# Weighing the four key tiles of a head group in one step of the TensorE program

## The diff under test

A group's weighing is left out in the steps of its first three query tiles; in the step of the fourth, all four key tiles are weighed one after the other.

```diff
                 b, s = divmod(T, STEPS)
                 i = s % NT
-                if i == 0:
+                if i < NT - 1:
                     return
                 pe.wait_ge(mask_done, T + 1)
-                weigh(b, s // NT, i - 1)
-                if i == NT - 1:
-                    weigh(b, s // NT, i)
+                for j in range(NT):
+                    weigh(b, s // NT, j)
```

## The program it belongs to

```python
qkv = x @ Wqkv                       # q, k, v: 16 heads of 16; rope on q and k
dist = idx[None, :] - idx[:, None]
allowed = (dist <= 0) & (dist >= -(w - 1))          # w = 128
scores = jnp.einsum('bhqd,bhkd->bhqk', q, k) / jnp.sqrt(jnp.float32(d))
scores = jnp.where(allowed[None, None], scores, -jnp.inf)
weights = jax.nn.softmax(scores, axis=-1)
out = jnp.einsum('bhqk,bhkd->bhqd', weights, v)     # the weighing
x = _layernorm(x + out.transpose(0, 2, 1, 3).reshape(Bx, Tx, C) @ Wout)
h = jax.nn.silu(_tlin(x, w1_w, w1_s)) * _tlin(x, w2_w, w2_s)
h = jax.nn.gelu(_tlin(h, h1_w, h1_s), approximate=False)
h = jax.nn.gelu(_tlin(h, h2_w, h2_s), approximate=False)
x = _layernorm(x + _tlin(h, w3_w, w3_s))
```

## Where the time went without the edit

| what | before |
|---|---|
| median of three runs | 1311.42 us |
| the profiled execution, and its span | 1305.13 us, 1303.3 us |
| TensorE busy (matmul) | 1247.2 us, 96% |
| VectorE, ScalarE, GpSimd busy | 801.5, 646.5, 535.3 us |
| TensorE's share of the chain that ended last | 88% |
| of that, the weighing (line 789) | 4% |
| the weighing: records, first and last start | 1024, 43.0 to 803.9 us |

### One profiled run, no edit

How to read it: one execution, slowest core, us unless ns; L and a number is a source line. 1 busy time by engine, 2 the same in 40 slices (tenths; PEclk the granted TensorE clock), 3 DMA queues, 4 the chain that set the end, 5 groups by cost and what they waited for, 6 DMA issues and landing times.

```text
span 1303.3 us, 21529 instructions
## 1 busy us (share of the span) xinstructions
PE 1247.2 (96%) x7140; PEld 988.3 (76%) x7140; DVE 801.5 (61%) x1498; ACT 646.5 (50%) x1857; POOL 535.3 (41%) x549
## 2 busy tenths in 40 slices
PE   5678999999999999999999999999999999999997
PEld 3445768777777777777777777788888888888886
DVE  5778745764765774775684672417767557557554
ACT  3665654643554564455364462247484373364332
POOL 2553765442452353353254571228734204204201
PEclk8768999999999999999999999999999999999999
DMA  5874599588578579579669977788895674674521
GB/s 142 249 204 97 158 304 314 186 254 272 192 209 296 192 205 307 173 208 300 214 183 311 316 281 250 282 290 309 280 407 169 207 275 157 205 272 159 178 97 49
DMA packets 111134, 298.32 MB, mean 229 GB/s; under 512 B 13552, under 2 KB 22384, under 8 KB 110896
## 3 DMA queue, kind: packets, MB, share of 16 engines
q1 hardware_dynamic: 110736, 296.55, 69.4%
q10 hardware_dynamic: 288, 0.39, 0.1%
HBM read 206.72 MB, written 81.00 MB: 221 GB/s over the span
## 4 chain that ended last, share of the span: by engine, by line
PE 88%; DMA 3%; POOL 3%; SPq 2%; ACT 2%; DVE 1%; issue 1%; ACTq 0%; DVEq 0%; POOLq 0%
PE bank L852 39%; PE bank L985 23%; PE bank L919 7%; PE bank L776 5%; PE bank L789 4%; PE bank L762 4%; PE bank L687 3%; PE bank L707 2%; PE bank L696 1%; POOL ring_lo L1604 1%; DMA ring_raw<-in_wffn 1%; DMA qk_d<-qk_lo 1%; PE bank L746 1%; DMA xT_raw<-in_xT 1%; ACT prob L1038 1%
## 5 line engine op out<-in xcount | busy, mean ns | idle before, releaser
L985 PE MATMUL bank<-op_hi,wc 128*128 128x512 f32 x880 | 281.4, 390 | 0.0
L1631 POOL TENSOR_TENSOR prob<-prob,inv 128x512 f32<-128x512 f32 x128 | 133.0, 1041 | 193.6 <-DVE inv L1299 193.6
L852 PE MATMUL bank<-h_hi,ring_hi 128*128 128x512 f32 x512 | 207.1, 405 | 3.3 <-POOL ring_lo L1604 2.9
L852 PE MATMUL bank<-h_hi,ring_lo 128*128 128x512 f32 x512 | 201.2, 393 | 0.0
L852 PE MATMUL bank<-h_lo,ring_hi 128*128 128x512 f32 x512 | 199.9, 390 | 0.0
L1038 ACT ACTIVATE prob<-merged_s,low 128x128 f32<-128x128 f32 x512 | 198.4, 398 | 0.2 <-DVE low L1279 0.2
L985 PEld LDWEIGHTS bank<-op_hi,wc 128*128 128x128 f32 x880 | 165.5, 188 | 33.4
L1028 ACT ACTIVATE merged_s<-bank 128x256 f32<-128x256 f32 x192 | 63.1, 381 | 253.5 <-PE bank L762 253.3
L985 PE MATMUL bank<-op_lo,wc 128*128 128x512 f32 x440 | 171.9, 391 | 0.0
L1275 DVE COPY_PREDICATED merged_s<-take_s,bank 128x256 f32<-128x256 uint8 x192 | 74.0, 439 | 89.8 <-ACT merged_s L1028 88.5
L1371 DVE TENSOR_TENSOR op_lo<-r,op_hi 128x512 fp32r<-128x512 f32 x112 | 96.7, 868 | 50.1 <-ACT op_hi L1117 49.9
(11 more groups left out here) (135 smaller groups left out, 2487.1 us busy)
## 6 DMA issues: line engine op xcount, KB each, us to landing
ring_hi<-w_hi_d SPq DMA_DIRECT2D x84, 512.0 KB, 5.3
ring_lo<-w_lo_d SPq DMA_DIRECT2D x84, 512.0 KB, 6.5
wc<-wc_d SPq DMA_DIRECT2D x84, 512.0 KB, 3.6
qk_s<-qk_d SPq DMA_DIRECT2D x124, 192.0 KB, 4.9
h_d<-h_s SPq DMA_DIRECT2D x64, 256.0 KB, 5.7
r<-h_d SPq DMA_DIRECT2D x64, 256.0 KB, 5.7
qk_d<-qk_hi SPq DMA_DIRECT2D x28, 512.0 KB, 6.6
wc_d<-wc SPq DMA_DIRECT2D x28, 512.0 KB, 5.3
```

What stands on the lines that cost most here:

```text
L852: mm = pe.matmul(acc[:, :], w, a, start=(first and n == 0), stop=(last and n == 2))
L985: mm = pe.matmul(ps_tile[m][:, :], wt, a, start=(o in OPENS and kk == 0 and n == 0), stop=(kk == QK - 1 and n == 2), skip_group_check=True)
L1631: pool.tensor_tensor(p[:], p[:], inv[T % 2][:].unsqueeze(2).broadcast_to([P, GH, P]), ALU.mult).then_inc(prob_ready, 1)
```

## A guess before measuring

The prediction took TensorE to bound the kernel from the 25th step on; 7.6 us gained by grouping less 2.9 us lost at the output projection gave net 4.7 us, forecast 1306.5 us, range 1302 to 1312.

## Timing with the edit

Faster: a run takes 0.55% less time than it did.

| | before | changed |
|---|---|---|
| median | 1310.25 us (8 runs, 1306.99 to 1312.45) | 1303.11 us (8 runs, 1300.59 to 1304.53) |
| ratio of the changed kernel to before | | 0.9945, 95% interval 0.9931 to 0.9960 |
| profiled execution, span | 1305.13, 1303.3 us | 1302.38, 1300.6 us |

The kernel is 7.1 us faster; the interval of the ratio stands for 5.2 to 9.0 us.

What follows compares the result with a forecast made beforehand.

Steps and rivals of the forecast that it cites:

- TensorE time is what a weighing costs: From the 25th step on: a weighing pays by the TensorE time it takes; matmuls keep number and shape, only grouping changes.
- A block has a fixed price of 0.14 us: Each weighing block on TensorE: time goes with columns (0.43 us eight wide records, 0.22 eight narrow) plus about 0.14 us fixed.
- 27 groups at 0.28 us, 7.6 us: Bound stretch, 27 of 32 head groups: one block costs 1.65 us against 1.93 in three, about 0.28 less each, 7.6 us.
- net sum of 4.7 us: Whole kernel: 7.6 us gained in the bound stretch less 2.9 us lost at the output projection.
- Once per block of 512 tokens the 0.57 us comes back as a longer wait at the output projection: Projection waiting for ScalarE to empty the shared bank: removed weighing returns as wait, five blocks in the bound stretch, 2.9 us lost.
- The first 24 steps count for nothing: First 24 steps: TensorE idles there for other reasons, so no gain was counted.
- The prediction's way to slower: First steps: four-tile block delays next scores 0.84 us, 1.7 at half clock; five groups cost 8.4 us, ending 1315; slower 0.06.

## Afterwards

### Why the prediction was right

The main cause: TensorE bounds the kernel from the 25th step on, and weighing a head group in one block costs it less time than in three. (A step of the TensorE program scores one query tile, transposes the weights of an earlier one and, from step 24 on, does 18 feed-forward matmuls; four steps make a head group. Steps are numbered from 0.) Four steps without a projection took 22.49 us before the change and 22.17 after, 0.32 us less for the same matmuls; with the new order from the sixth head group on alone the kernel took 1304.69 us against 1310.15, and with it in the first five groups alone it took 1309.40, no difference.

**TensorE time is what a weighing costs.** Right. A step that lost its weighing became 0.58 us shorter (5.71 to 5.13), but for the five in which the output projection follows, and the step that took all four key tiles became 0.86 longer (5.93 to 6.79). Those are, within 0.02 us, the 0.57 and 1.65 - 0.79 = 0.86 us that TensorE's timeline gives for the blocks themselves; these steps show no wait for another engine.

**A block has a fixed price of 0.14 us.** Right between these neighbours, and incomplete as a rule. The prediction split 0.57 us for eight wide records (256 columns) and 0.79 for eight wide and eight narrow ones (128 columns) into 0.43, 0.22 and a fixed 0.14. The starts within a block bear the split out: sets of four records begin 0.216 us apart when they are wide and 0.109 when narrow, so time goes with columns. With the block cut in two in one step, the parts took 1.00 and 0.79 us against 1.65 in one, 0.14 more, as forecast. But that step grew by 0.36 us in all, because the transposes stood 0.59 us instead of 0.41 when a weighing came next; and with the whole block put behind the transposes the step grew by 0.18 us with no block more. So the price belongs to changes between the weighing's matmuls, 32 columns of the array wide, and the others, and a block between scores and transposes adds only one change to one that is there anyway. That it is the width, and not something else in which these matmuls differ, is argued: no run varied the width alone. The cut cost all of the gain (1310.33 us). The empty steps are not what paid, since with the cut they stayed empty. Nor are the removed waits on semaphores: a block, with its wait ahead of it, starts 0.43 us after the first score matmul, and in a step without a block the transposes start just as late, so this wait costs TensorE nothing that the trace shows.

Most of the 0.14 us stands behind the block: from the start of its last four records to the first transpose 0.22 us pass behind narrow ones and 0.33 behind wide ones, 0.11 above their usual distance either way; the other 0.02 lies between its first two sets. The weight loader, too, stood idle ahead of the transposes' weights, for 0.20 us behind narrow records. The Trainium skill says in "TensorE: Matmul & The Clock Gate", under "Step-by-step: what each phase is for", that TensorE pulls a weight load ahead of running matmuls when the row groups do not conflict or the load goes to the background weight buffer. Within a block the trace agrees, 32 loads going along with their matmuls in 1.45 us; at the change it shows the 0.20 us of idle loading instead. Why the load waits there no run here tells.

**27 groups at 0.28 us, 7.6 us.** Two sizes were off against each other, so that the net sum of 4.7 us came out near the 4.6 us of the steps partly by luck. A group without the projection gained 0.32 us, not 0.28; the 0.04 lies in the feed-forward matmuls, which took 4.30 us in each step before the change, and 4.28 in the steps without a weighing and 4.29 in the step with all four after it. But the groups before step 33 gain little: in step 32 TensorE waits for GpSimd's part of the first weights (`ring_lo`), first in the kernel before, then in the changed one:

```profile
181.02 0.50 PE L852 MATMUL bank<-h_hi,ring_hi 128*128 128x512 f32 x1 [2.35 <-POOL ring_lo L1604]
181.94 0.79 PE L851 MATMUL bank<-h_hi,ring_hi 128*128 128x512 f32 x1 [3.49 <-POOL ring_lo L1603]
```

That step took 9.4 to 11.6 us in the eight profiles, whatever was saved ahead of it. The new order lost more there than the old: behind this wait some matmuls start 0.43 us apart and not 0.23, TensorE at 1.2 and not 2.4 GHz. They are 8 in the three profiles with three weighings in these groups (granted clock of the step 0.82 to 0.84) and 11 to 14 in the five with one (0.69 to 0.70), so that from the end of the wait to step 33 pass 5.9 us in the first and 6.7 to 7.1 in the others. The length of the wait does not part them: it was 3.7 us in the second profile of the kernel before, with 8, and 2.8 us with the block behind the transposes, with 13. The prediction had no such term, and what sets the clock back for longer is not shown. From step 36 on 24 groups count: 19 x 0.32 - 5 x 0.30 = 4.6 us; the two profiles differ by 4.4 us in that stretch.

**Once per block of 512 tokens the 0.57 us comes back as a longer wait at the output projection.** Right, and the amount too. The projection shares a bank with the value projection ahead of it and waits until ScalarE has copied that out. Removing the weighing in between left that step at 8.93 us (8.94 before), turned the 0.32 us less of such a group into 0.30 more (29.43 to 29.73 us for its four steps) and let the distance from the last transpose to the projection grow from 0.39 to 0.95 us, five times in the bound stretch. When ScalarE made that copy ahead of the scores, not behind them, the distance was 0.03 us, each of the five steps took 8.00 us, and the kernel 1299.94 us.

**The first 24 steps count for nothing.** Right in sum. The prediction's way to slower was a block that stands 0.84 us longer in front of the next scores, 1.7 at half clock, in each of five groups, 8.4 us in all. With the new order in the first five groups alone the block did take 1.6 and 1.7 us longer in the two worst steps, and these steps were 2.4 to 2.9 us longer than in the two profiles of the kernel before; but the steps without a weighing gave it back, and the ratio was 0.9998 (0.9989 to 1.0008). That fear was right in its mechanism and wrong in adding up five losses without the gains of the steps between.

**1306.5 us.** The measured 1303.1 lies in the range, 3.4 us under the likeliest value: 1.2 of that is the kernel before, whose median was 1311.42 in the three runs that the prediction started from and 1310.25 in eight, the rest is a gain larger than forecast. (The prediction's own terms give 1311.42 - 4.7 = 1306.7, and 1.65 - 0.79 is 0.86, not 0.84; neither matters.) The steps from 36 on account for 4.6 us, the run with the new order from the sixth group on for 5.5 (3.8 to 7.7), the timed difference is 7.1 with an interval from 5.2 to 9.0. So the mechanism is shown, and about 2.5 us of the gain is not explained. It may be scatter: two profiled executions of the unchanged kernel took 1305.1 and 1311.8 us with equal ordinary steps, 3.0 us apart at step 33 and 3.4 more in three waits for weights from memory. Whether the changed kernel meets these waits more seldom is not settled.

### What to carry to other kernels

On a bound TensorE, read the price of a small matmul group from the start of its first matmul to the start of what follows, in two places with different counts: the part that does not grow with the count is what grouping saves, and it depends on the neighbours. As far as these runs go, put matmuls that use the array in the same shape side by side, and a group of another shape where the shape changes anyway. Before summing such gains, look in each step for the next wait behind the removed work: here five of the 27 groups gave back more than they won, and one reordered copy on another engine took the wait away (3.2 us less in all).

### What the runs showed of the hardware that was not expected

- Weights 128 columns wide, loaded behind a weighing whose weights are 32 columns wide, come late: the loader was idle for 0.20 us behind narrow records (128 columns streamed) and, before the change, for 0.41 us behind a block that ended with wide ones (256 columns); the weight loads of the kernel before:

```profile
500.35 0.16 PEld L789 LDWEIGHTS bank<-probT,v_s 128*32 128x32 f32 x8
500.92 0.42 PEld L776 LDWEIGHTS bank<-ident_s,prob 128*128 128x128 f32 x4 [0.41 <-issue]
```

  The loader's idle time is not what TensorE loses: its matmuls start 0.11 us late behind either kind. So by these rows nothing is won by ending a block with its shorter matmuls.
- Behind the same wait the clock came back later with the new order: in step 32 the granted clock was 0.82 to 0.84 in three profiles with three weighings per group and 0.69 to 0.70 in five with one, about 1 us of time. What decides it no run here tells; TensorE had stood idle there for 2.4 to 3.7 us with the old order and for 2.8 to 3.6 with the new.
- Step lengths on a bound TensorE repeat within about 0.02 us between executions and kernels, while two executions of the unchanged kernel lay 6.6 us apart (1305.1 and 1311.8), most of it in a few waits for transfers and ahead of step 33. Differences of a tenth of a microsecond per step were read from one profile each.
